# Attention and gated FFN block on eight cores: K and Q stacked by TensorE with a selection matrix in place of DMAs

## The chip, the cores and the metric

The kernel is one program that runs on all 8 NeuronCores of one Trainium2 chip. The metric is the device time of one execution in microseconds (us), taken on the slowest core. TensorE has a load path for its stationary operand (PEld) and a matrix path (PE); VectorE is DVE in the profile, ScalarE ACT, GpSimd POOL, and SyncE (SP) issues the DMAs.

## The reference

Four batches of 1024 tokens with 256 features pass one block: normalisation, causal attention with 16 heads of 16, normalisation and residual; then normalisation, a gated FFN with a Walsh-Hadamard transform of its 1024 hidden features, normalisation and residual.

```
x = x + ln(attn(ln(x)));   x = x + ln(ffn(ln(x)))
attn: q, k, v = x Wq', x Wk', x Wv';  softmax(causal(q k' / 4)) v;  out Wo' + bo
ffn:  silu(x W1') * (x W3') -> fwht along the 1024 features -> W2'
```

All is float32.

## The kernel before

Two cores share a batch: each takes every other token as a query (512 of them) and all 1024 tokens as keys. float32 operands are split into a high and a low part (`fp32r`) and a product is three matmuls: high by high, low by high, high by low. For the scores the three parts are stacked instead: `Ks` and `Qs` hold, for every pair of heads, 64 rows a head. Two rows carry the maxima (in Q) and ones (in K), three slots of 16 rows carry K high, K low, K high beside Q high, Q high, Q low. One 64-row matmul then gives a whole score, with the maximum taken off, and the two heads of a pair lie in the upper and lower half of the rows.

The projections leave K and Q in `kT` and `qT` (high and low), with other rows. `stack_heads` (L293) moves them: for each chunk c of tokens and each half m of the heads, 12 DMAs of 16 rows by four pairs, all issued by SyncE. Before this `clear_queries` (L682, ScalarE) clears Qs and `ones_in_keys` (L933, GpSimd) fills Ks with ones. The first scores of a unit wait for the 12 DMAs of their half (L439).

The work is cut into named units, and `STEP_ORDER` (L69) is one order written out by hand that every engine walks through, taking what is its own. B transposes normalised x, J projects K or Q (n from 0 to 7), P projects values, M computes a piece of scores to find the row maxima, X moves the maxima into Qs, C joins them, S computes scores of a step t, K masks them, V multiplies with the values, O and A transpose the output, W projects it, R is the residual, L transposes it, U and G are the FFN's hidden part, H and Tfly the Hadamard transform of W2, D, E, F the second product, Y and Q the outcome. Tw13, Two and Tw2 split late weights into high and low parts. N are keep-awake matmuls on a block of zeros.

There are eight units u of attention (two halves of the queries by four groups of heads). Steps S0 to S15 belong to the first half, S16 to S47 to the second. A piece M is one matmul group into two PSUM banks, then `reduce_maxima` (L787, VectorE, one reduction of 1024 elements a row). A step S is one matmul group, then `probabilities` (L605, ScalarE, exp). M, X, S, H, W, L, U and D take their banks from a ring of three pairs: a unit waits for the reader of the unit three before it (`wait_for_banks`, L420). J and P use banks 4 to 7, then 6 and 7.

On SyncE's queue the order is x, wk, wq, x, wv, keep, the stacks of chunk 0, w1 and w3, the stacks of chunk 1, wo, had, bias, xq, and w2 after four w13 parts are split (L324).

Of the kernel before, what the change touches and what calls it, by code (L numbers as in the profile page):

```python
# [22 lines left out]
P = 128  # L23
# [54 lines left out]
S8 K9 K10 M4.2 N12.1 N13.1  # L78
S9 M4.3 N14.2
S10 Tw13.7 M4.4 V7 M4.5 M4.6 K11 N15.3 K12 C4 V8 N16.1  # L80
# [62 lines left out]
def build():  # L143
# [11 lines left out]
    with es:  # L155
# [87 lines left out]
        def ring_reader(u):  # L243
# [6 lines left out]
            if kind == "X":  # L250
                return x_rows1, n + 1
# [847 lines left out]
```

## Time and profile before

| what | value |
|---|---|
| time, median of 2 runs | 161.52 us (160.56 to 162.49) |
| profiled execution | 161.67 us |
| span of its slowest core, core 5 | 160.1 us |
| spans of the cores | 155.9 to 160.1 us |
| busy: PE, DVE, POOL, ACT | 141.3, 108.3, 86.0, 83.9 us |
| PE instructions | 1395 |
| bytes moved on core 5 | 11.56 MB in 9158 packets |

The profiled execution lasts a little longer than its span, which goes from the first to the last instruction of a core. Busy times of engines overlap. A wait names the instruction that released it. The rows below are of core 5 unless they say otherwise.

### The profile page before, as it was taken

The numbers are of one execution on the slowest core, as the hardware profiler recorded it, in microseconds if no ns is written. First come the engines' busy times: TensorE is split into PE (matmuls) and PEld (weight loads), VectorE is DVE, ScalarE is ACT, GpSimd is POOL, SyncE is SP. The second block draws the span as 40 slices with busy tenths as digits, with TensorE's granted clock in tenths as the row PEclk, the third lists the DMA queues.
The fourth block names the chain that finished last, engine by engine and source line by source line (L and its number), as shares of the span: only waits on it lengthen the run. The fifth ranks groups of instructions, "written<-read, shape, count | busy, mean of one in ns | idle before, by whom it ended". The sixth has DMA issues, their size and how long they took to land.

```text
span 160.1 us, 4373 instructions; the slowest of 8 cores (155.9 to 160.1 us)
## 1 busy us (share of the span) xinstructions
PE 141.3 (88%) x1395; PEld 107.6 (67%) x1395; DVE 108.3 (68%) x215; ACT 83.9 (52%) x143; POOL 86.0 (54%) x141
## 2 busy tenths in 40 slices
PE   5959778989898999699989999899999998999960
PEld 1437757787654666486556755478679998899950
DVE  1869838969846996336999999941323795777343
ACT  5865342154479736446646747767982441353400
POOL 7838887103259984035969799323180185134520
PEclk9999999999999999779999999999999999999997
DMA  4652855499996679000000000000000000002002
GB/s 127 155 193 58 164 138 141 106 227 263 231 238 159 91 100 308 15 0 0 2 4 2 4 2 0 4 0 4 0 0 4 2 6 0 0 0 70 0 0 68
DMA packets 9158, 11.56 MB, mean 72 GB/s; under 512 B 1072, under 2 KB 7088, under 8 KB 9136
## 3 DMA queue, kind: packets, MB, share of 16 engines
q1 hardware_dynamic: 9136, 11.28, 29.1%
q8 instruction: 12, 0.20, 0.6%
q14 instruction: 10, 0.08, 0.2%
HBM read 6.03 MB, written 0.52 MB: 41 GB/s over the span
## 4 chain that ended last, share of the span: by engine, by line
PE 53%; DVE 23%; issue 11%; DMA 4%; ACT 3%; POOL 2%; SPq 2%; POOLq 0%; DVEq 0%; ACTq 0%
PE ps L345 21%; DVE mp L797 13%; PE ps L482 7%; PE ps L501 7%; DMA Pt<-wvT 4%; PE ps L570 4%; PE ps L448 4%; DVE mp L794 3%; PE ps L581 2%; PE ps L455 2%; PE ps L364 2%; DVE Qs L801 1%; PE ps L517 1%; POOL kT_lo L941 1%; SPq L288 1%
## 5 line engine op out<-in xcount | busy, mean ns | idle before, releaser
L610 ACT ACTIVATE Pt<-ps 128x1024 f32<-128x1024 f32 (+3 forms) x48 | 37.9, 810 | 17.5 <-PE ps L482 17.1
L797 DVE TENSOR_REDUCE mp<-ps 128x2 f32<-128x1024 f32 x32 | 38.1, 1219 | 0.9 <-PE ps L448 0.6
L990 POOL TENSOR_SCALAR_AFFINE_SELECT Pt<-Pt 128x256 f32<-128x256 f32 x32 | 13.4, 427 | 20.3 <-ACT Pt L610 19.9
L345 PE MATMUL ps<-wqkv_hi,w_hi 128*128 128x256 f32 x128 | 22.6, 289 | 0.2 <-issue 0.2
L501 PE MATMUL ps<-Pt,Vg 128*32 128x256 f32 (+3 forms) x384 | 22.6, 338 | 0.2
L482 PE MATMUL ps<-Qs,Ks 64*128 64x256 f32 (+3 forms) x192 | 20.5, 302 | 2.3 <-DVE Qs L801 0.8
L448 PE MATMUL ps<-Ks,Qs 64*128 64x512 f32 (+1 forms) x96 | 20.7, 426 | 1.7 <-DVE mp L797 1.2
L482 PEld LDWEIGHTS ps<-Qs,Ks 64*128 64x128 f32 x192 | 14.5, 185 | 9.6 <-issue 8.1
L345 PEld LDWEIGHTS ps<-wqkv_hi,w_hi 128*128 128x128 f32 x128 | 18.1, 191 | 0.8 <-issue 0.4
L941 POOL TENSOR_TENSOR kT_lo<-hid,kT_hi 128x256 fp32r<-128x256 f32 x16 | 12.2, 785 | 7.2 <-ACT kT_hi L603 7.1
L880 DVE SCALAR_TENSOR_TENSOR hid<-hid,ps 128x256 f32<-128x256 f32 x16 | 6.7, 420 | 13.8 <-ACT hid L661 13.8
L448 PEld LDWEIGHTS ps<-Ks,Qs 64*128 64x128 f32 x96 | 9.8, 187 | 6.1 <-issue 5.6
L501 PEld LDWEIGHTS ps<-Pt,Vg 128*32 128x32 f32 x384 | 9.5, 110 | 6.4 <-issue 3.2
L794 DVE TENSOR_REDUCE mp<-ps 128x4 f32<-128x1024 f32 x8 | 9.8, 1222 | 5.7 <-PE ps L455 5.7
L661 ACT ACTIVATE hid<-ps 128x256 f32<-128x256 f32 x16 | 6.2, 385 | 14.1 <-PE ps L345 14.1
L455 PEld LDWEIGHTS ps<-stairs,pick 64*128 64x128 f32 x128 | 12.1, 185 | 1.8 <-issue 1.4
L345 PE MATMUL ps<-wqkv_hi,w_lo 128*128 128x256 f32 x64 | 12.9, 283 | 0.0
L455 PE MATMUL ps<-stairs,pick 64*128 64x128 f32 x128 | 11.5, 245 | 1.3 <-issue 1.3
L938 POOL TENSOR_TENSOR rs<-ve,mhalf 128x2 f32<-128x2 f32 x10 | 7.0, 704 | 10.0 <-DVE ve L740 10.0
L941 POOL TENSOR_TENSOR xT_lo<-stage,xT_hi 128x512 fp32r<-128x512 f32 x4 | 5.1, 1286 | 12.2 <-ACT xT_hi L603 12.2
L941 POOL TENSOR_TENSOR w_lo<-stage,w_hi 128x512 fp32r<-128x512 f32 x8 | 10.1, 1275 | 0.4 <-ACT w_hi L603 0.3
L957 POOL TENSOR_TENSOR stage<-stage 128x256 f32<-128x256 f32 x12 | 8.5, 729 | 2.8 <-ACT stage L603 2.8
(111 smaller groups left out, 284.7 us busy)
## 6 DMA issues: line engine op xcount, KB each, us to landing
Ks<-kT_hi SPq DMA_DIRECT2D x16, 128.0 KB, 4.6
stage<-x SPq DMA_DIRECT2D x4, 256.0 KB, 4.8
Ks<-kT_lo SPq DMA_DIRECT2D x8, 128.0 KB, 4.2
Qs<-qT_hi SPq DMA_DIRECT2D x16, 64.0 KB, 3.2
stage<-w1T SPq DMA_DIRECT2D x1, 1024.0 KB, 7.2
stage<-w3T SPq DMA_DIRECT2D x1, 1024.0 KB, 11.4
stage<-w2T SPq DMA_DIRECT2D x1, 1024.0 KB, 12.9
Qs<-qT_lo SPq DMA_DIRECT2D x8, 64.0 KB, 2.5
```

Source lines behind the costliest of these rows:

```text
L345: mm = nc.tensor.matmul(dst, left(part[0], k), right(part[1], k), start=(n == 0), stop=(n == 3 * KC - 1))
L448: mm = nc.tensor.matmul(banks[:, half, at:at + w], Qs[rows, 2 * g + pp, i * P:(i + 1) * P], Ks[rows, 2 * g + pp, k0:k0 + w], start=True, s ...
L455: mm = nc.tensor.matmul(banks[:, half, to:to + P], pick[rows, part, :], stairs[rows, :], start=False, stop=(part == 1))
L482: mm = nc.tensor.matmul(banks[:, half, w * pp:w * (pp + 1)], Ks[rows, 2 * g + pp, kb * P:(kb + 1) * P], Qs[rows, 2 * g + pp, q0:q0 + w], s ...
L501: mm = nc.tensor.matmul(Vp[32 * h:32 * h + 32, q0:q0 + w], Vg[:, kb, HG * g + h, :], Pt[:, t % PBUF, h, 0:w], start=(t == FIRST[u]), stop= ...
L610: nc.scalar.activation(Pt[:, t % PBUF, :, 0:w].rearrange("p (a f) q -> p f a q", f=2), ring(("S", t))[:, :, 0:2 * w].rearrange("p f (a q) ...
L794: nc.vector.tensor_reduce(mp[:, :, slot].rearrange("p (a f) -> p f a", f=2), banks.rearrange("p f (a q) -> p f a q", a=2), AX.X, ALU.max, ...
L797: nc.vector.tensor_reduce(mp[:, 2 * pair:2 * pair + 2, slot], banks, AX.X, ALU.max, negate=True).then_inc(m_red, 1)
L938: nc.gpsimd.tensor_tensor(rs[:, at:at + count], ve[:, at:at + count], mhalf[:, 0:count], ALU.pow).then_inc(s_rs, 1)
L941: return nc.gpsimd.tensor_tensor(dst, src, hi.bitcast(F32), ALU.subtract)
L957: last = nc.gpsimd.tensor_tensor(dst[:, c], src[:, c], src[:, o], ALU.add)
L990: nc.gpsimd.affine_select(out=diagonal, in_=diagonal, compare_op=ALU.is_ge, fill=0.0, base=1, pattern=[[0, HG], [2, P // 2]], channel_mult ...
```

## The change

The DMAs of `stack_heads` are replaced by units I0 to I15, one for each of chunk, half, pair offset and K or Q. A unit is four matmuls of 64 rows: the stationary operand is a part of a 0/1 matrix `sel`, sent from the host, that puts each row of `kT` or `qT` into its rows of the stack; the high and the low part accumulate in PSUM. `stack_copy` (ScalarE) writes the result into Ks, with the ones added as a bias per partition, or into Qs. The columns of Wq and Wk are laid out so that a unit's rows belong to two pairs. I joins the ring of banks, whose rotation is 0, 4, 2 instead of 2, 4, 0. `clear_queries` and `ones_in_keys` go. All J but the first two now use banks 6 and 7, as all P do. The selection matrix lies where a late weight part comes, so two w13 parts wait for the last stack.

The order of SyncE's loads changes: `sel` behind wv, w1 and w3 without stacks around them, bias and xq behind w2. The masks on GpSimd are split, `pick_mask` and the ones of Vg become units k and o. `means` adds EPS for two tiles in one instruction. The order of the units is new from start to end, with 14 keep-awake matmuls in place of 37.

```diff
-B2 P0 P1 B3 J4 J5 M0.0 N0.1 M0.1 M0.2 M1.0 M1.1 J6 M1.2 C0 J7 X0 P2
-S0 K0 M2.0 M2.1 M2.2 K1 C1 C2
-S1 P3
-S2
-S3 Tw13.0 M3.0 M3.1 M3.2 N1.1 N2.1 X1 N3.1 C3 N4.1 N5.2 N6.1 X2 V0 V1
-S4 V2 K2 V3 K3 K4 K5 K6
-S5
-S6 N7.2 O0 Tw13.1
-S7 K7 Tw13.2 V4 Tw13.3 N8.1 N9.1 N10.2 N11.1 X3 K8 Tw13.4 Tw13.6 Tw13.5 M4.0 M4.1 V5 V6
...
-S17 V14 V15 K16 K17 M5.3 Two.0 N17.2 O2 H0 H1 O3 M5.4
+w2 s2 s3 n2 n3 l1 J0 l0 l2 c0 J1 J2 p2 p3 P0 B2 B3 I0 I1 J3 P1 I2
+k0 I3 o0 M0.0 J4 M0.1 M0.2 J5 J6 C0 C1 I4 M1.0 J7 I5 M1.1 M1.2 Tw13.0 Tw13.1 M2.0 P2 X0
+I6 K0 M2.1
+S0 K1 K2 N0.2 M2.2 I7 I8 I9 I10 M3.0
+S1 N1.2 N2.1
+S2 C2
+S3 I11 I12 M3.1 X1 K3 Tw13.2 Tw13.3 K4 K5 P3 I13 I14 M3.2 V0
+S4 X2
+S5 V1 V2 V3 M4.0 I15
+S6 O0 V4 K6 K7
+S7 M4.1
...
+S17 V14 V15 K16 K17 O2 M5.3 M5.4 H0 Tfly.3 H1 O3 M5.5
...
-            n = 2 * ((RING_AT[u] + 1) % 3)
+            n = (0, 4, 2)[RING_AT[u] % 3]
...
-            stack_heads(0)
             sp.wait_ge(l_T, 4)
...
-            stack_heads(1)
...
+            sp.wait_ge(w13_lo, 4)
+            sp.dma_start(fly_b, w2T.rearrange("(c p) n -> p c n", p=P)).then_inc(w2_in, 16)
             sp.dma_start(bias[:], bo.rearrange("(o n) -> o n", o=1).to_broadcast([P, D])).then_inc(bias_in, 16)
...
-                if g in (0, 2) and k == 0:
-                    pe.wait_ge(heads_in[half_q][g // 2], 16 * 12)
+                if k == 0:
+                    pe.wait_ge(stack_out, STACKS.index(("Q", half_q, g // 2, g % 2)) + 1)
...
+            def stack(n):
+                what, c, m, a = STACKS[n]
+                raw, width = (kT, CH) if what == "K" else (qT, QCH)
+                if n == 0:
+                    pe.wait_ge(picks_set, 1)
+                wait_for_banks(("I", n))
+                banks = ring(("I", n))
+                for h, ready in enumerate((proj_hi, proj_lo)):
+                    pe.wait_ge(ready, PROJECTIONS.index((what, c, m)) + 1)
+                    for half in range(2):
+                        rows = slice(64 * half, 64 * (half + 1))
+                        mm = nc.tensor.matmul(banks[:, half, 0:width], picks[rows, "KQ".index(what), h, a, :], raw[h][rows, c, m],
+                                              start=(h == 0), stop=(h == 1))
+                mm.then_inc(stack_full, 1)
...
+                    if n >= 6:
+                        act.wait_ge(stack_full, len(STACKS))
...
+            def stack_copy(n):
+                what, c, m, a = STACKS[n]
+                pairs, banks = slice(4 * m + 2 * a, 4 * m + 2 * a + 2), ring(("I", n))
+                act.wait_ge(stack_full, n + 1)
+                if what == "K":
+                    if n == 0:
+                        act.wait_ge(keys_one_set, 2)
+                    nc.scalar.activation(Ks[:, pairs, CH * c:CH * (c + 1)], banks, ACT.Identity, bias=keys_one[:]).then_inc(stack_out, 1)
+                else:
+                    copy(Qs[:, pairs, QCH * c:QCH * (c + 1)], banks[:, :, 0:QCH]).then_inc(stack_out, 1)
...
-                for i in range(count):
-                    dve.wait_ge(s_mv, n + i + 1)
-                    nc.vector.tensor_scalar(ve[:, at + i:at + i + 1], mv[:, at + i, 1:2], EPS, None, ALU.add).then_inc(s_ve, 1)
+                dve.wait_ge(s_mv, n + count)
+                nc.vector.tensor_scalar(ve[:, at:at + count], mv[:, at:at + count, 1], EPS, None, ALU.add).then_inc(s_ve, 1)
```

## Rows read from the trace of the kernel before

**Rows 1.** Spans of the cores: span, mean granted TensorE clock

```profile
core 2: 155.9 us, clock 0.997
...
core 5: 160.1 us, clock 0.984
```

**Rows 2.** Chain of waits, core 5: share of the span by engine

```profile
PE 53%; DVE 23%; issue 11%; DMA 4%; ACT 3%; POOL 2%; SPq 2%; POOLq 0%; DVEq 0%; ACTq 0%
```

**Rows 3.** Stretches, core 5: length; busy PE, PEld, DVE, ACT, POOL; clock; DMA

```profile
36.00:50.00 14.00, 12.90 (x159) 9.36 (x156) 9.17 (x12) 8.29 (x17) 6.41 (x15) 1.00 1.02 240
50.00:63.00 13.00, 12.02 (x158) 7.55 (x154) 12.59 (x14) 8.83 (x17) 10.75 (x16) 1.00 0.73 154
...
73.00:100.00 27.00, 25.89 (x308) 16.48 (x308) 25.48 (x43) 17.02 (x24) 23.37 (x39) 1.00 0.01 2
...
120.00:150.00 30.00, 29.31 (x240) 28.57 (x241) 20.41 (x60) 11.16 (x31) 10.92 (x15) 1.00 0.04 11
```

**Rows 4.** Timeline of core 5, issues of SyncE: start us, duration us

```profile
13.68 2.88 SPq L304 DMA_DIRECT2D Ks<-kT_hi  x4
...
53.15 0.38 SPq L325 DMA_DIRECT2D stage<-w2T  x1
```

**Rows 5.** Timeline of core 5, VectorE, 24 to 64 us

```profile
25.74 1.21 DVE L794 TENSOR_REDUCE mp<-ps 128x4 f32<-128x1024 f32 x1
...
36.98 2.35 DVE L797 TENSOR_REDUCE mp<-ps 128x2 f32<-128x1024 f32 x2
...
50.55 2.36 DVE L797 TENSOR_REDUCE mp<-ps 128x2 f32<-128x1024 f32 x2
...
62.19 0.69 DVE L801 CAST Qs<-ps 2x512 fp32r<-2x512 f32 x1
```

**Rows 6.** Timeline of core 5, TensorE, four matmuls of 512 columns

```profile
49.55 0.71 PE L448 MATMUL ps<-Ks,Qs 64*128 64x512 f32 x4
```

**Rows 7.** Groups by form, core 5: busy us, mean ns of one

```profile
L797 DVE TENSOR_REDUCE mp<-ps 128x2 f32<-128x1024 f32 x32 | 38.1, 1219 | 0.9 <-PE ps L448 0.6 <-PE ps L455 0.2
L610 ACT ACTIVATE Pt<-ps 128x1024 f32<-128x1024 f32 x24 | 24.1, 1023 | 9.6 <-PE ps L482 9.4
...
L364 PE MATMUL ps<-warm 128*128 128x256 bf16 x37 | 7.4, 283 | 0.4 <-DVE qT_lo L728 0.4
...
L728 DVE TENSOR_TENSOR qT_lo<-ps,qT_hi 128x256 fp32r<-128x256 f32 x8 | 3.3, 415 | 1.2 <-ACT qT_hi L603 0.9 <-issue 0.3
...
L740 DVE TENSOR_SCALAR ve<-mv 128x1 f32<-128x1 f32 x20 | 3.0, 154 | 0.3
...
L728 DVE TENSOR_TENSOR kT_lo<-ps,kT_hi 128x512 fp32r<-128x512 f32 x4 | 2.7, 684 | 1.3 <-ACT kT_hi L603 1.3
...
L603 ACT ACTIVATE Vg<-ps 128x512 f32<-128x512 f32 x4 | 2.4, 598 | 3.6 <-PE ps L345 3.6
```

**Rows 8.** DMA issues of the page: KB each, median us to landing

```profile
stage<-w3T SPq DMA_DIRECT2D x1, 1024.0 KB, 11.4
```

**Rows 9.** Stretch 62 to 70 us of all cores: core 2, then core 5

```profile
62.00:70.00 8.00, 7.94 (x80) 6.10 (x76) 3.75 (x7) 5.47 (x9) 2.21 (x4) 1.00 0.01 2
...
62.00:70.00 8.00, 6.47 (x63) 4.80 (x60) 3.71 (x6) 4.26 (x7) 0.96 (x4) 0.79 0.24 80
```

**Rows 10.** Chain of waits of core 5, 64 to 73 us: start, us

```profile
64.35 1.30 issue
```

**Rows 11.** Timeline of core 2, VectorE, around the Hadamard units

```profile
61.17 0.69 DVE L801 CAST Qs<-ps 2x512 fp32r<-2x512 f32 x1
...
68.98 0.21 DVE L824 RECIPROCAL rden<-ps 128x8 f32<-128x8 f32 x1 [2.59 <-PE ps L517]
```

**Rows 12.** One stretch of core 5 after the gap, columns as rows 3

```profile
67.00:68.00 1.00, 1.00 (x8) 0.50 (x5) 0.41 (x2) 0.45 (x1) 0.00 (x0) 0.50 0.07 16
```

**Rows 13.** Timeline of core 5, VectorE, at the end

```profile
153.98 0.43 DVE L731 BATCH_NORM_STATS2 st<-ps 128x6 f32<-128x256 f32 x1 [3.56 <-PE ps L570]
```

**Rows 14.** VectorE on tile Qs, core 3, 55 to 66 us: ns, start

```profile
L801 DVE CAST Qs<-ps x1: 689/689/689, 62.4 to 62.4; 2x512 fp32r<-2x512 f32 x1
```

More of the change, by code:

```diff
@@ L66 @@
 NV = S // 256
+STACKS = [(what, c, m, a) for c in range(NC) for m in range(2) for a in range(2) for what in "KQ"]
 STEP_ORDER = """
[L69 to L80 removed]
@@ new lines @@
+S6 O0 V4 K6 K7
+S7 M4.1
+S8 M4.2 Tw13.4 C3 V5
+S9 M4.3 K8 V6 V7 M4.4 K9 Tw13.6 Tw13.5 K10 Tw13.7 N3.2
+S10 M4.5 N4.1 K11 N5.1 N6.1 N7.1 X3
+S11 N8.1 O1 M4.6
+S12 C4 M5.0 V8 V9 V10
+S13 K12 K13 N9.1 M5.1 Two.0 V11 K14 X4
+S14 V12 K15 V13
+S15
+S16 Tfly.0 M5.2
+S17 V14 V15 K16 K17 O2 M5.3 M5.4 H0 Tfly.3 H1 O3 M5.5
+S18 M5.6 A0
+S19 K18 Tfly.2 M6.0 V16
+S20 Tfly.1 M6.1 V17 C5 K19 K20
+S21 Tfly.4 M6.2 M6.3 V18 V19 K21 Tfly.5
+S22 X5 V20
+S23 M6.4
+S24 M6.5 V21
+S25 M6.6 A1 K22 K23 V22 M7.0 K24 K25
@@ L135 @@
 PROJECTIONS = [(what, c, m) for c in range(NC) for m in range(2) for what in "KQ"]
-EARLY = [("J", n) for n in range(4)] + [u for u in ORDER if u[0] in "JP" and u not in (("P", 0), ("P", 1))]
-BANK_OF = {(kind, n): 6 + n % 2 for kind, n in EARLY}
-BANK_OF.update({("J", n): 4 + n for n in range(4)})
-BANK_OF["P", 0], BANK_OF["P", 1] = 0, 1
+EARLY = [u for u in ORDER if u[0] in "JP"]
+BANK_OF = {u: 6 + n % 2 for n, u in enumerate(u for u in EARLY if u not in (("J", 0), ("J", 1)))}
+BANK_OF["J", 0], BANK_OF["J", 1] = 4, 5
 def build():
@@ L251, in ring_reader @@
                 return x_rows1, n + 1
+            if kind == "I":
+                return stack_out, n + 1
             if kind == "H":
@@ L589, in _ @@
             warm_up(WARM_BETWEEN)
-            for n in range(4):
-                project(n)
-            step = {"N": keep_awake, "B": transpose_x, "J": project, "M": maxima, "X": maxima_to_rows, "P": project_values, "S": scores,
+            step = {"N": keep_awake, "I": stack, "B": transpose_x, "J": project, "M": maxima, "X": maxima_to_rows, "P": project_values, "S": scores,
                     "V": values, "O": output, "A": output_transposed, "W": project_output, "L": transpose_normed, "U": up, "H": hadamard}
@@ L906, in _ @@
             nc.vector.memset(mcat[:].bitcast(F32), 0.0).then_inc(mcat_zero, 1)
+            nc.vector.memset(keys_one[:], 0.0).then_inc(keys_zero, 1)
+            dve.wait_ge(keys_zero, 1)
+            for row in (0, 64):
+                nc.vector.memset(keys_one[row:row + 2], 1.0).then_inc(keys_one_set, 1)
             first_stats(0)
@@ L1087 @@
     }
+    sel = np.zeros((2, 2, 2, DH, 2, 2, 2, 2, P // 2), np.float32)
+    for head in range(2):
+        for d in range(DH):
+            for a in range(2):
+                for what, h, slots in ((0, 0, (0, 2)), (0, 1, (1,)), (1, 0, (0, 1)), (1, 1, (2,))):
+                    for slot in slots:
+                        sel[:, a, head, d, what, h, a, head, 2 + DH * slot + d] = 1
+    shared["sel"] = laid(sel.reshape(P, 8 * P))
     batches = np.asarray(L0_attn_x)
```

197 lines of the change are left out of this document (77 added, 120 removed).

## The prediction

> **What bounds the kernel now.** I read the cores first. The profiled execution took 161.67 us, 1.57 us more than the 160.1 us span of its slowest core, core 5; core 2 needs only 155.9 us [rows 1]. So there is a part that every core pays and a part that only some pay. The chain of waits comes next: matrix work is its largest share and the reductions of the maxima on VectorE (L797, L794) stand behind it [rows 2]. The stretches say where: from 50 to 63 us and from 73 to 100 us VectorE is busy 97% and 94% of the time, so there the 40 reductions set the pace; from 36 to 50 us VectorE and ScalarE both have gaps; from 120 us on TensorE is full and sets the pace [rows 3]. TensorE's busy share is no help before that, since it counts a matmul's latency too.
>
> Ahead of the first reduction stand the DMAs that stack K and Q. SyncE issues twelve for a half of the heads, the first at 13.68 us; the first four take 2.88 us to issue [rows 4], so all take some 8 us. The first scores go out after the last has landed; the first reduction starts at 25.74 us [rows 5].
>
> **The change, part by part.**
>
> *The stacking itself.* 48 DMAs go; 16 units of four 64-row matmuls come, eight for K (512 columns) and eight for Q (256 columns), and 16 ScalarE copies. Four 64-row matmuls of 512 columns take 0.71 us with their latency [rows 6]; I take 0.5 us of TensorE for a K unit and 0.3 us for a Q unit, since the next unit overlaps the drain: 6.4 us, at most 9.7 us if nothing overlaps (0.71 and 0.5). It is paid in stages that TensorE does not bound, and 23 of 37 keep-awake matmuls leave (200 ns of busy time each [rows 7]), 4.6 us. So I cost TensorE at nothing, and at 1.8 us to 5.1 us if it were the bound. The copies: a K copy reads 128x1024 from PSUM, the shape of the longest exponential, 1.02 us; a Q copy 128x512, as the copy of V, 0.60 us [rows 7]: 13.0 us on ScalarE, against two clears of Q that go. Those and the two memsets of Ks on GpSimd lie beside the first loads and the projections; I give nothing for them.
>
> *The start.* I lay rows end to end on core 5's clock. The order puts statistics and normalisation of the last x tiles ahead of the first low parts, so the last transposes end near 17.4 us. The selection matrix (512 KB) is issued behind the wvT load and I let it land near 14 us; ScalarE rounds it in about 1.0 us, before it is needed. First K and Q stack 17.4 to 18.2, projection J3 and the values P1 until 20.4, two more stacks until 21.15, first scores until 21.85: the first reduction starts at 22.0 us, 3.7 us sooner. If the matrix landed 2 us later, this would be 1 us later, as three copies stand behind it. From there VectorE is nearly without gaps: J4 to J7's low parts (two of K at 0.68 us, two of Q at 0.41 us), nine reductions of 1.22 us, one row copy of 0.69 us, about 1 us of waiting [rows 5, 7]. The ninth reduction (M2.2) ends at 36.85 us, against 39.33 us now [rows 5]: 2.5 us sooner. The wait of ScalarE for w1 and w3 does not bite: they are now issued at 17.6 us and by the 11.4 us that the later one takes now [rows 8] land at 29 us; ScalarE comes to them at 29.8 us.
>
> *The middle.* Here the lead is lost. From the end of X0's row copy, 33.8 us, ScalarE has in its queue before the exponential of S8: five K copies (5.1 us), five Q copies (3.0), the exponentials of S0 to S7 (5.7), two row copies (1.2), two weight parts (1.3), one V and one output copy (1.0): 17.3 us without a gap, and 0.8 us for hand-overs: 51.9 us. Scores and maxima share three pairs of banks with the stacks and wait for these copies, so M3.1 comes at 41.9 us, X2 near 47 us, M4.0 at 49.5 us. Now M4.0 starts at 50.55 us [rows 5], but with X3 and O0 behind it, which the new order has still ahead (1.2 us). From M4.0 VectorE needs nine reductions (11.0), X3 (0.7), O0 and O1 (1.0), the join (0.4) and some 0.6 of waiting until X4: 63.2 us, against 62.19 us now [rows 5]. I take +1.0 us. The ends: -2.5 us if the lead survives, +7 us if each of these copies stands in line with the score that waits for it.
>
> *The stall on some cores.* From 62 to 70 us core 5 has TensorE busy for 6.47 us at a granted clock of 0.79, core 2 for 7.94 us at 1.00 [rows 9]. Core 5's chain has 1.30 us there in which TensorE waits for nothing that the profile shows, in the middle of one group of matmuls [rows 10]. Of the eight cores the four with a DMA share of 0.13 or more in that stretch show such a gap, the four with 0.04 or less none; the two rows are one of each kind. What is still moving is w2, issued at 53.15 us behind 24 late stacks and four other loads [rows 4]. In the new kernel no stack stands ahead, and the wait for the fourth w13 part ends near 46 us, so w2 lands some 8 us earlier, away from here. From X4's row copy to the end core 5 needs 160.1 - 62.19 = 97.9 us, core 2 155.9 - 61.17 = 94.7 us [rows 1, 5, 11]: 3.2 us. I take all of it; the lower end is nothing, if the stall only moves.
>
> The Trainium skill (TensorE: Matmul & The Clock Gate, Why this matters for your kernels) says that a gap in TensorE's work throws it back to the slow clock. The trace agrees: after the gap core 5's granted clock falls from 1.00, which is 2.4 GHz, to 0.50, which is 1.2 GHz [rows 12]. The page speaks against this change, as keep-awake matmuls go; that is the fourth rival below.
>
> *The Hadamard stage.* On core 2 VectorE waits 2.59 us while the two Hadamard units run [rows 11]. The new order puts one more reduction (M5.4) ahead of them, 1.2 us of that gap, and VectorE is the bound afterwards [rows 3]: -1.2 us, between 0 and -2.6 us.
>
> *The tail.* Thirteen of the fourteen keep-awakes after S15 go, 0.12 to 0.2 us each, part of them in real gaps; `means` adds EPS for two tiles in one instruction, 0.15 us less on each of three chains that end late [rows 7]. I take -0.9 us, between 0 and -2.6 us. Moving the bias and xq loads behind w2 costs nothing: their reader R0 comes in the stage from 73 to 100 us, when both have long landed. The first outcome tiles (Y0) go behind the last hidden part, where VectorE is idle for 3.56 us before the end [rows 13]; they need about 3 us and are covered; without that cover they cost 1 us.
>
> The sum on core 5: 160.1 - 3.2 + 1.0 - 1.2 - 0.9 = 155.8 us. Core 3 reaches X4's row copy at 62.4 us, 0.2 us later than core 5 [rows 14], so the slowest is 156.0 us, and with 1.57 us around it **157.6 us**, 2.4% under the median of 161.52 us, from which the profiled execution differs by 0.15 us.
>
> The Trainium skill (ScalarE: Activation LUTs, What ACT_TABLE_LOAD costs) gives 93 ns more for an activation with a per-partition bias, as the K copies have. No row shows one; by the page five K copies in the ScalarE stretch would add 0.5 us.
>
> **The rivals.**
> 1. *The lead is kept.* For it: ScalarE was busy only 8.3 of 14 us from 36 to 50 us [rows 3], and w13 parts could move behind. Against it: the 17.3 us above have no gap to give. X4 then comes at 59.7 us instead of 63.2 us: 154.1 us.
> 2. *The stall and the slow clock stay.* The half-megabyte of weights still lands in the attention stage, only earlier. The term of 3.2 us goes: 160.8 us.
> 3. *Slower: ScalarE becomes the bound.* Place: the S0 to S8 stretch, where all ten copies stand ahead of exponentials in one queue. Price: if the rotation of three bank pairs lets no copy run beside a score, the 8.1 us of copies come on top of today's order, less the 1.0 us that I count: +7.1 us, 164.7 us, and past 164.75 us with the least other loss. It decides once S8's exponential starts after 58 us. Against it: before, ScalarE was idle 40% of that time.
> 4. *The clock falls.* With fewer keep-awakes a thin stretch of TensorE between 36 and 50 us drops to 1.2 GHz. A mean of 0.79 over 8 us is 3.4 us at the low clock [rows 9], and it cost core 5 about 1.9 us (3.2 less 1.30); over 14 us, half of it behind ScalarE, about 4 us: 161.6 us. Against it: the stacks give TensorE work there.
>
> That the change doesn't do what it says is hardly possible: the DMAs are gone from the program.
>
> **How the numbers follow.** Forecast 0.44, lead kept 0.20, stall stays 0.21, ScalarE bound 0.10, slow clock 0.05. A difference of 2% is about what a measurement of this kernel can tell; that is below 158.3 us or above 164.75 us. Faster: 0.30 of the forecast's 0.44, 0.19 of the first rival, 0.01 of the second: 0.50. Slower: 0.08 of the third, 0.02 of the others: 0.10. The rest, 0.40, is within 2%. The range reaches down past the first rival by its other ends (153.0 us) and up past the second and fourth (163.0 us); the forecast's own range is 155.6 to 159.6 us.
>
> **What would show it.** Right: first reduction near 22 us; ScalarE almost full from 34 to 52 us and S8's exponential near 52 us; X4's row copy near 63 us; no unexplained gap of TensorE over 0.7 us in any core between 60 and 72 us, spans of the cores within 1.5 us; one more reduction inside the Hadamard stage. Wrong: X4 before 61 us (the lead is kept) or after 65 us (ScalarE binds), a core with a granted clock under 0.98, or a first reduction after 24 us.

## The result and the profile after

The changed kernel takes 163.67 us (median of 11 runs, 162.76 to 165.56); the kernel before, beside it on the same chip, 162.26 us. The ratio is 1.020 [1.014, 1.026]: slower, by about 2%. It leaves out disturbed executions, of which the kernel before had more, so it is not the quotient of the medians (1.009). The forecast of 157.6 us was wrong, and so was its range, which ended at 163.0 us.

The profiled execution took 164.54 us. Spans and granted clocks of four of its cores, to set beside [rows 1]:

```profile
core 0: 159.6 us, clock 0.985
...
core 2: 163.0 us, clock 0.959
...
core 5: 161.1 us, clock 0.973
...
core 7: 161.7 us, clock 0.959
```

No core is fast any more as core 2 was (155.9 us), and all eight have a granted clock under 0.99. The page's clock by fortieths of the span (core 2, tenths of full speed) and the chain of waits say where; the chain, of core 2 too, stands against [rows 2], which is of core 5:

```profile
PEclk9996999999999999999999995599999999999996
...
PE 71%; issue 7%; DVE 6%; ACT 6%; DMA 5%; SPq 1%; DVEq 1%; POOLq 0%; POOL 0%; ACTq 0%
```

The first 6 and the 55 are a dip near 14 us and one from 98 to 105 us; the kernel before ends at a low clock too. VectorE's share of the chain fell from 23% to 6%, TensorE's rose from 53% to 71%: it is now TensorE's queue that the rest waits for. The stretches of core 5, columns as in [rows 3]:

```profile
12.00:16.00 4.00, 3.90 (x14) 3.33 (x14) 3.25 (x13) 2.65 (x5) 3.05 (x4) 0.57 0.08 30
36.00:50.00 14.00, 12.16 (x133) 9.42 (x131) 8.61 (x8) 12.38 (x19) 7.32 (x11) 1.00 0.00 1
50.00:63.00 13.00, 12.48 (x169) 8.42 (x167) 10.73 (x14) 9.66 (x18) 8.16 (x14) 1.00 0.48 132
62.00:70.00 8.00, 7.55 (x115) 5.00 (x113) 5.75 (x9) 6.11 (x10) 4.60 (x9) 1.00 0.01 2
73.00:100.00 27.00, 24.34 (x279) 15.70 (x278) 23.58 (x38) 16.46 (x23) 20.70 (x37) 0.96 0.01 3
```

Three things are to be seen. From 36 to 50 us ScalarE rose from 8.29 to 12.38 us and VectorE fell to 8.61 us, so the reductions wait longer there. From 62 to 70 us, where [rows 9] had 0.79, the clock is 1.00: the stall is gone, as on all eight cores. From 73 to 100 us the clock is under 1, which it was not before. VectorE's timeline on core 5 has the milestones of [rows 5]; a bracket is the wait ahead of an instruction and what released it:

```profile
22.71 0.42 DVE L732 TENSOR_TENSOR qT_lo<-ps,qT_hi 128x256 fp32r<-128x256 f32 x1 [1.06 <-ACT qT_hi L603]
24.15 1.23 DVE L797 TENSOR_REDUCE mp<-ps 128x4 f32<-128x1024 f32 x1 [1.01 <-PE ps L442]
26.43 0.69 DVE L732 TENSOR_TENSOR kT_lo<-ps,kT_hi 128x512 fp32r<-128x512 f32 x1 [1.05 <-ACT kT_hi L603]
...
38.27 1.23 DVE L800 TENSOR_REDUCE mp<-ps 128x2 f32<-128x1024 f32 x1 [0.49 <-PE ps L442]
41.70 1.23 DVE L797 TENSOR_REDUCE mp<-ps 128x4 f32<-128x1024 f32 x1 [2.21 <-PE ps L442]
44.91 1.23 DVE L800 TENSOR_REDUCE mp<-ps 128x2 f32<-128x1024 f32 x1 [1.98 <-PE ps L442]
...
65.87 0.69 DVE L804 CAST Qs<-ps 2x512 fp32r<-2x512 f32 x1
```

| core 5, us | before | forecast | after |
|---|---|---|---|
| first reduction starts | 25.74 | 22.0 | 24.15 |
| ninth reduction (M2.2) ends | 39.33 | 36.85 | 39.50 |
| from there to X4's row copy | 22.9 | 26.35 | 26.4 |
| X4's row copy starts | 62.19 | 63.2 | 65.87 |
| from there to the end | 97.9 | 92.6 | 95.2 |
| span | 160.1 | 155.8 | 161.1 |

So the middle came out as priced, the start is 2.65 us late, the back half is 2.63 us long, and the slowest core is 1.9 us behind core 5 and not 0.2.

The costs of the new operations, groups by form on core 5:

```profile
L700 ACT ACTIVATE Ks<-ps,keys_one 128x1024 fp32r<-128x1024 f32 x8 | 8.9, 1109 | 0.3 <-PE ps L456 0.2
...
L603 ACT ACTIVATE Qs<-ps 128x512 fp32r<-128x512 f32 x8 | 4.7, 591 | 0.3 <-PE ps L456 0.3
```

A Q copy costs what I took (0.591 against 0.60 us). A K copy takes 1.109 us where I took 1.02. The Trainium skill (ScalarE: Activation LUTs, What ACT_TABLE_LOAD costs) gives 93 ns more for such a bias; the trace agrees to within 7 ns (1109 against 1023 ns for the exponential of the same shape in [rows 7], 86 ns more).

### The profile page after: what moved, and what is told of

It is laid out like the page before. It is cut to its first block, busy times and chain, and to the rows that moved or that the text cites. A ratio compares the mean times of both kernels' runs of the same rounds, so it can differ in the third digit from the quotient of the medians.

```text
span 163.0 us, 4437 instructions; the slowest of 8 cores (159.2 to 163.0 us)
## 1 busy us (share of the span) xinstructions
PE 146.3 (90%) x1436; PEld 112.9 (69%) x1436; DVE 108.1 (66%) x208; ACT 92.6 (57%) x158; POOL 78.3 (48%) x139
## 4 chain that ended last, share of the span: by engine, by line
PE 71%; issue 7%; DVE 6%; ACT 6%; DMA 5%; SPq 1%; DVEq 1%; POOLq 0%; POOL 0%; ACTq 0%
PE ps L339 26%; PE ps L484 9%; PE ps L503 9%; PE ps L435 7%; PE ps L572 7%; DMA Pt<-wqT 5%; PE ps L456 4%; PE ps L442 3%; ACT Pt L610 3%; PE ps L583 2%; DVE mp L800 2%; PE ps L519 2%; DVE mp L797 1%; DVE Vg L818 1%; DVE Qs L804 1%
## 5 line engine op out<-in xcount | busy, mean ns | idle before, releaser
L484 PE MATMUL ps<-Qs,Ks 64*128 64x256 f32 (+3 forms) x192 | 21.7, 311 | 3.6 <-DVE mp L797 1.2
L484 PEld LDWEIGHTS ps<-Qs,Ks 64*128 64x128 f32 x192 | 15.3, 192 | 12.7 <-issue 12.2
L937 POOL TENSOR_TENSOR kT_lo<-hid,kT_hi 128x256 fp32r<-128x256 f32 x16 | 11.5, 744 | 18.7 <-ACT kT_hi L603 18.7
L339 PEld LDWEIGHTS ps<-wqkv_hi,w_lo 128*128 128x128 f32 x64 | 9.9, 191 | 0.0
```

The lines of the kernel that those rows point to most:

```text
L339: mm = nc.tensor.matmul(dst, left(part[0], k), right(part[1], k), start=(n == 0), stop=(n == 3 * KC - 1))
L484: mm = nc.tensor.matmul(banks[:, half, w * pp:w * (pp + 1)], Ks[rows, 2 * g + pp, kb * P:(kb + 1) * P], Qs[rows, 2 * g + pp, q0:q0 + w], s ...
L937: return nc.gpsimd.tensor_tensor(dst, src, hi.bitcast(F32), ALU.subtract)
```

## The experiments

The kernel of e2 is the base of e5 to e8, of f1 to f3, and of all g and h; the others go out from the changed kernel, f4 from the kernel before. Medians over the eight cores of each profiled execution, in us; where two medians stand, the second is of the kernel before on the same chip, and a ratio only where there is one. "X4" is the start of X4's row copy:

| run | time, before | ratio | first reduction | X4 | X4 to end | spans |
|---|---|---|---|---|---|---|
| before | 161.5 | | 25.1 | 61.95 | 95.4 | 155.9 to 160.1 |
| after | 163.7, 162.3 | 1.020 [1.014, 1.026] | 22.9 | 64.6 | 95.2 | 159.2 to 163.0 |
| e1_table | 164.0, 162.5 | 1.023 [1.006, 1.040] | 23.2 | 64.9 | 95.2 | 158.9 to 163.0 |
| e2_awake | 161.3, 162.5 | 1.008 [1.000, 1.016] | 23.2 | 64.9 | 93.6 | 157.9 to 159.1 |
| e3_selwait | 164.5, 162.5 | 1.025 [0.980, 1.069] | 23.5 | 65.2 | 95.7 | 158.8 to 163.4 |
| e4_qdve | 164.7, 162.5 | 1.026 [1.003, 1.048] | 23.3 | 65.3 | 95.8 | 159.1 to 162.8 |
| e5_m3first | 165.6, 162.4 | | 23.1 | 68.1 | 93.6 | 160.3 to 163.6 |
| e6_dma1 | 166.2, 162.4 | | 23.3 | 67.1 | 93.2 | 155.5 to 164.4 |
| e7_start | 161.0, 162.4 | | 23.7 | 65.4 | 93.3 | 157.5 to 159.5 |
| e8_late_w2 | 161.7, 162.4 | | 23.5 | 65.1 | 93.8 | 158.5 to 159.8 |
| f1_m0first | 164.3, 161.4 | 1.016 [1.008, 1.025] | 22.4 | 67.8 | 93.6 | 160.1 to 162.5 |
| f2_w2mid | 160.7, 161.4 | 1.008 [1.002, 1.013] | 23.1 | 64.8 | 93.6 | 158.0 to 159.2 |
| f3_hybrid | 162.6, 161.4 | 1.015 [1.009, 1.021] | 24.1 | 65.6 | 93.4 | 157.5 to 160.3 |
| f4_before_no_n19 | 161.4, 161.4 | 1.003 [0.994, 1.012] | 24.9 | 61.5 | 95.1 | 155.6 to 161.4 |
| g1_p1late | 162.1, 162.3 | 1.020 [1.013, 1.026] | 23.0 | 66.0 | 93.6 | 158.9 to 160.5 |
| g2_p12late | 165.0, 162.3 | 1.037 [1.029, 1.044] | 22.8 | 68.6 | 93.6 | 161.8 to 163.9 |
| g3_double | 164.8, 162.3 | 1.036 [1.030, 1.042] | 24.6 | 68.0 | 93.5 | 161.0 to 163.1 |
| g4_p1start | 161.6, 162.3 | 1.017 [1.011, 1.023] | 22.9 | 65.9 | 93.3 | 158.7 to 160.1 |
| h1_extra | 165.5, 159.5 | 1.046 [1.016, 1.076] | 22.8 | 65.7 | 93.6 | 157.6 to 163.6 |
| h2_extra_late | 161.5, 159.5 | 1.014 [1.006, 1.022] | 22.8 | 64.5 | 93.6 | 157.8 to 159.7 |

### The clock near 100 us: e2, f4

```diff
 e2: -S27 ... R0.2 V26         +S27 ... R0.2 V26 N10.4
     -S28 M7.2 M7.3            +S28 N11.4 M7.2 M7.3
 f4: -... M7.1 M7.2 N19.3      +... M7.1 M7.2
```

> The changed kernel with eight keep-awake matmuls put back between V26 and M7.2, where TensorE is idle for some 1.9 us in three gaps ahead of the fall of the granted clock near 97 us. Theory A (the fall comes from these gaps and costs time behind 97 us): no core has a granted clock under 0.95 between 94 and 106 us, the last reduction comes 1 us sooner, spans of cores without another fall 158.2 us. Rival 1 (VectorE sets the pace there, the clock costs nothing): the clock stays up, and the spans stay at 159.6 us within 0.3 us. Rival 2 (the gaps are not what lowers the clock): the clock falls all the same.

> The kernel before with the three keep-awakes behind M7.2 (N19) taken out and nothing else. Theory A (these three are what holds the clock there): the granted clock falls to 0.50 near 95 us on the cores and the spans grow by 1 to 3 us. Rival (the gaps in the changed kernel come from its new order of M7, scores and residual parts, and the keep-awakes only fill them): the clock of the kernel before stays over 0.98 until 150 us, spans within 0.5 us of the kernel before.

On core 0 of the changed kernel two stretches (columns as in [rows 3]) and TensorE's timeline in the first of them show the fall and what was ahead of it:

```profile
92.00:96.00 4.00, 2.46 (x31) 1.58 (x32) 3.97 (x6) 1.41 (x2) 2.27 (x5) 1.00 0.02 4
96.00:100.00 4.00, 4.00 (x42) 2.60 (x42) 3.42 (x11) 2.81 (x4) 2.53 (x5) 0.61 0.00 2
```

```profile
92.08 0.47 PE L484 MATMUL ps<-Qs,Ks 64*128 64x192 f32 x4 [0.42 <-ACT Pt L610]
...
94.31 0.44 PE L484 MATMUL ps<-Qs,Ks 64*128 64x128 f32 x4 [0.76 <-DVE mp L797]
...
95.44 0.84 PE L484 MATMUL ps<-Qs,Ks 64*128 64x64 f32 x8 [0.69 <-DVE mp L800]
```

TensorE waits three times for VectorE or ScalarE and is busy 2.46 of 4 us; then its clock falls, on every core, to 0.50: the fall comes between 96.5 and 98.5 us and lasts 3.3 to 3.5 us, on cores 2 and 7 6.8 us. With eight keep-awakes in these waits, core 0 of e2:

```profile
92.00:96.00 4.00, 3.31 (x46) 2.25 (x44) 3.97 (x6) 2.43 (x3) 2.41 (x5) 1.00 0.02 4
96.00:100.00 4.00, 4.00 (x56) 2.90 (x55) 3.77 (x11) 3.47 (x5) 2.74 (x5) 1.00 0.01 2
```

VectorE is as busy as in the row above (3.97 us), the clock stays at 1.00, and all cores run from X4 to the end in 93.5 to 93.7 us: 1.1 to 2.5 us less a core. The two cores of e3 and e4 whose clock happened not to fall show 93.7 and 93.8. In f4 the three keep-awakes that the kernel before had there are gone, and its clock stays up: the new order makes these gaps, the lost keep-awakes only leave them bare.

### The late first reduction: e1, e3, e7

```diff
 e1: +act.wait_ge(warm_set, 1); copy(table[:], warm[:, 0:1])      # first on ScalarE
 e3: +sp.wait_ge(w_in[1], 16)                                     # ahead of sel's load
 e7: -s3 n2 n3 l1 J0 l0 l2 c0 J1 J2 p2 p3 P0
     +s3 n2 l1 J0 n3 l0 p2 l2 c0 J1 J2 p3 P0                      # with e1's edit
```

> The changed kernel with one more activation of ScalarE, a one-column copy of the warm tile, ahead of its first weight rounding. Theory A (the table load of 1.28 us now stands on the path behind the wkT load, since the clears of Q that used to cover it are gone): the load runs near 2 us, the first reduction of the cores with an early wkT comes at 21.7 us instead of 22.8 us, X4's row copy at 63.3 us instead of 64.5 us, spans about 1.1 us shorter. Rival (another operand is late next, such as GpSimd's low part of wk or the low part of x): the load moves, but the first reduction gains less than 0.4 us and the time does not change.

> The changed kernel with the load of the selection matrix issued only once wkT has landed. Theory A (512 KB more among the first loads delay wkT, on some cores by 1 to 2 us, and TensorE then starts at the slow clock): wkT takes 5 to 6 us on every core instead of 5.6 to 7.2 us, the first reductions of the cores lie within 0.8 us instead of 2.5 us, no core has a slow clock between 10 and 18 us, and the slowest core gains 1 to 2 us. Rival (wkT is late for another reason): the spread stays at 1.3 us or more. If the matrix itself is late then, its rounding starts after 13.5 us and the first reductions do not gain.

> The changed kernel with the keep-awakes of e2_awake, the early table load of e1_table, and another order of the start: GpSimd's rstd of the third x tile ahead of its low part of wv, and VectorE's low part of J0 ahead of the last normalisation. Theory A (the first reduction waits for the chain wv landing, low part of wv on GpSimd, rstd, normalisation, last transposes, low part of K, first stack; so the table load alone gave nothing): the first reduction comes at 21.5 to 22.0 us on cores with an early wkT instead of 22.7 to 22.9 us, and the spans fall by as much. Rival (another chain is late next, such as the rounding of the selection matrix or the transposes of the last x tile): less than 0.3 us.

ScalarE's timeline in the changed kernel (core 5) has a table load between the landing of wkT and the first rounding; e1 (core 4) has it long before; the third fence is VectorE in e1:

```profile
8.23 1.28 ACT L603 ACT_TABLE_LOAD   x1 [8.23 <-DMA Pt<-wkT]
```

```profile
1.81 1.28 ACT L604 ACT_TABLE_LOAD   x1 [1.81 <-DVE warm L911]
```

```profile
22.86 1.23 DVE L800 TENSOR_REDUCE mp<-ps 128x4 f32<-128x1024 f32 x1 [1.26 <-PE ps L443]
```

The load left ScalarE's path, and the first reduction stayed at 22.86 us (22.72 to 22.87 on cores 0, 1, 3, 4 and 6 of the changed kernel). Nor does the selection matrix set it: with its load held back the cores still lie 2.1 us apart, and wkT still takes 4.3 to 7.2 us to land. e7 did not bring the first reduction forward: its two earliest cores have it at 22.56 and 22.67 us, the median is 23.7 us. It took 0.3 us off the way from X4 to the end (93.3 against 93.6 us), for a reason that was not isolated. What did come out of e1 and e3 is which cores are late: cores 2, 5 and 7 of the changed kernel, those with a late wkT (7.2, 6.1 and 6.4 us, the others 4.7 to 5.6), and they also show the clock of the row at 12 to 16 us above.

### What X0 waits for: f1, g1, g2, g4, g3

```diff
 f1: -I0 I1 J3 P1 I2 k0 I3 o0 M0.0 J4 M0.1 M0.2    +I0 I1 k0 o0 J3 M0.0 P1 M0.1 I2 I3 J4 M0.2
 g1: -J3 P1 I2 ... M2.0 P2 X0 ... S1 N1.2 N2.1     +J3 I2 ... M2.0 P1 X0 ... S1 P2
 g2: P1 behind S1, P2 behind S2 C2                 g4: g1 with e7's start
 g3: -for h in (0, 1)                              +for h in (0, 1, 0, 1)[2 * c:]   # matmuls of I0 to I7 twice
```

> The changed kernel with the keep-awakes of e2_awake, and the first maxima (M0.0, M0.1) moved ahead of the values P1 and the stacks I2 and I3 on TensorE. Theory A (the first reduction is late because TensorE does J3, P1 and two more stacks first; VectorE is idle for 3 of the 5 us from 20 us on): the first reduction comes at 20.6 to 21.6 us on the cores that now have 22.7 to 23.4 us, X0's row copy 0.5 to 1 us sooner, and the spans fall by 0.5 to 1 us. Rival (the units behind are only pushed back, and what X0 and the middle wait for, the stacks and the projections, comes no sooner): the first reduction moves, X0 and X4 stay within 0.3 us or come later.

> The changed kernel with the keep-awakes of e2_awake; the values P1 (1.45 us of TensorE) leave the place ahead of the second pair of stacks, P1 takes the place of P2, and P2 goes behind the scores S1. Theory A (TensorE is the bound from 18.8 to 35 us, so the stacks' 3.6 us count there in full): the ninth reduction starts 1.2 to 1.6 us sooner, near 35.7 us where e2_awake has 37.3 us, X0's row copy near 33.3 us; of that X4 keeps 0.5 to 1.5 us. Rival (VectorE, busy 95% from 25 to 36 us, is the bound): first reduction sooner by 1.4 us, ninth by less than 0.5 us.

> As g1_p1late, but P1 goes behind S1 and P2 behind S2, so that 2.9 us of TensorE leave the stretch ahead of X0. Theory A (TensorE is the bound until X0): X0's row copy comes 2 to 2.9 us sooner than the 34.7 us of e2_awake; if the middle is then longer by the same, X4 stays. Rival (VectorE is the bound): as g1_p1late, X0 within 0.4 us of it.

> g1_p1late with the early table load and the order of the start of e7_start. Theory A: the two gains add up (with the end of the projections no longer behind P1, the start's chain decides): X0 0.3 to 0.8 us sooner than in g1_p1late, spans 156.5 to 158 us, time 159 to 160 us. Rival: no more than g1_p1late.

> The changed kernel with the keep-awakes of e2_awake, the four matmuls of each of the first eight stacks issued twice into the same banks (the second time writes the same values). Theory A (TensorE is the bound there): six stacks stand ahead of X0, so X0's row copy comes some 2.5 us later than the 11.5 us behind the first reduction plus 0.9 us for that reduction itself, X0 near 37.3 us in all. Rival (another engine is the bound): X0 later by less than 1 us.

f1 brought the first reduction to 22.38 us but X0's row copy to 37.6 us, 2.9 us later: the reductions behind the first had to wait. g1 took a unit of 1.45 us of matrix work out of TensorE's queue, and the next stack then waits (core 0, TensorE):

```profile
20.98 0.50 PE L456 MATMUL ps<-kT_hi,w_hi 64*128 64x512 f32 x2 [0.84 <-DVE w_lo L732]
```

It waits for VectorE's low parts of the last x tiles, which hold the pair of banks that the stack needs. X0 comes at 34.5 us (34.7 in e2), so 1.45 us less of TensorE's work gained 0.2 us, and the middle is 1.3 us longer; g2 gains 0.4 us at X0 and pays more (X4 at 68.6 us, the clock down between 34 and 45 us on all cores). g4 added the 0.3 us of e7 and 0.1 us at X0. But TensorE is not idle cover either: with the first eight stacks twice as long, g3 has, on VectorE's timeline of core 0,

```profile
24.85 1.23 DVE L798 TENSOR_REDUCE mp<-ps 128x4 f32<-128x1024 f32 x1 [2.59 <-PE ps L442]
...
37.11 0.69 DVE L805 CAST Qs<-ps 2x512 fp32r<-2x512 f32 x1
```

1.4 us more to the first reduction and 2.2 us more to X0 than e2, medians of the cores. So TensorE sets the start, and the chain through VectorE and ScalarE is about as late behind it: taking from one alone gives nearly nothing, adding to TensorE costs in full.

### The middle: e4, e5, e6, f3

```diff
 e4: Q stacks 9, 11, 13, 15 copied by nc.vector.tensor_copy, not by ScalarE
 e5: -M2.2 I7 I8 I9 I10 M3.0    S1 N1.2 N2.1        +M2.2 I7 M3.0 I8 I9    S1 N1.2 N2.1 I10
 e6: I8 to I15 out; stack_heads(1) by SyncE ahead of w2, the second halves of Qs and Ks cleared first
 f3: e6 with the layout of Wq and Wk of the kernel before, so stacks of 128 rows and a sel of 1 MB; w2 behind S8's exponential, bias and xq later
```

> The changed kernel with the last four Q stacks (I9, I11, I13, I15) copied out of the banks by VectorE instead of ScalarE. Theory A (the copies fill ScalarE from 34 to 52 us, and its busy time sets when the scores and maxima behind it go): 2.4 us leave ScalarE there, the exponential of S8 and M4.0 come 1.2 to 2 us sooner, X4's row copy 1 to 2 us sooner. Rival (the order in which stacks and maxima take turns in the three bank pairs sets the pace, whoever copies): M3.0, M3.1 and X4 move by less than 0.4 us, or later by the 0.4 to 0.6 us of each copy on VectorE.

> The changed kernel with the keep-awakes of e2_awake and one change of order: M3.0 goes ahead of the stacks I8 to I10 instead of behind them. Theory A (not the busy time of ScalarE but the order sets the middle: a unit waits until the reader of the unit three places before it in the bank pairs is done, so four stacks ahead of M3.0 and two ahead of M3.1 make VectorE wait 2.2 and 2.0 us): M3.0 starts 1 to 1.7 us sooner after X0's row copy than the 6.0 us it takes in the changed kernel; X4's row copy, now 30.2 us behind X0's, comes 0.5 to 1.5 us sooner. Rival 1 (the sum of stacks, scores and copies through three bank pairs is what counts, in any order): M3.0 moves, but M4.0 and X4 stay within 0.4 us. Rival 2 (ScalarE's queue): as rival 1.

> The changed kernel with the keep-awakes of e2_awake, the first eight stacks by TensorE as in the change, the last eight (second half of the tokens) by 24 DMAs as in the kernel before, issued behind the had load; Q's second half is cleared by ScalarE and K's second half set by GpSimd. Theory A (the stacks I8 to I15 in the middle take turns in the bank pairs and cost the middle about 3 us): without them X4's row copy comes 2 to 3.5 us sooner behind X0's than 30.2 us, and the spans fall to about 156 us. Rival (the DMAs are late or collide again, and M4.0 waits for them, or w2 behind them lands in the stage near 65 us and stalls TensorE on some cores): X4 gains less than 1 us, or single cores lose 2 to 3 us behind X4.

> As e6_dma1 (first eight stacks by TensorE, last eight by 24 DMAs, keep-awakes of e2_awake), with the weights laid out as in the kernel before, so that both ways of stacking write the same rows: the selection matrix is twice as wide (1 MB, two roundings' time on ScalarE) and the stacks contract 128 rows. The w2 load waits for S8's exponential, bias and xq for the last w13 part, so that the code packets of TensorE that e6_dma1 shows at 47 and 64.5 us on its undisturbed cores do not lie behind loads. Theory A (the stacks in the middle cost 2.6 us, and the stall of e6_dma1 was a code packet behind loads): X4's row copy comes 27.5 to 28 us behind X0's on all cores, no gap of TensorE over 0.7 us without a releaser, spans 155.5 to 157.5 us, time 157.5 to 159.5 us. Rival (the stacking DMAs disturb TensorE wherever they lie): gaps and low clock on half of the cores again, spans up to 164 us. If the larger matrix lands late, the first reduction comes up to 1.5 us later.

My price for the middle rested on a full ScalarE. Stretches of 19 us around S0 to S8, first the changed kernel, then e4 (core 0 of both):

```profile
33.00:52.00 19.00, 16.99 (x196) 12.76 (x194) 12.37 (x13) 16.52 (x25) 8.41 (x14) 1.00 0.14 35
```

```profile
33.40:52.40 19.00, 16.88 (x195) 12.87 (x194) 14.13 (x16) 14.77 (x21) 8.42 (x14) 1.00 0.13 41
```

ScalarE has 1.75 us less to do in e4, and yet from X0's row copy to X4's it takes 30.56 us against 30.15 us; M3.0 and M3.1 come as far behind X0 as before. The four copies went to VectorE, busy 14.13 us instead of 12.37 and so not full either. So ScalarE's busy time does not set the middle. What does is in the chain of waits: in these 19 us of the changed kernel no step of it is ScalarE's, and its largest line is the stacks' own matmuls on TensorE (L456). These are all their steps on the chain of core 0 (start, us):

```profile
17.80 0.92 PE ps L456 x8
...
21.20 0.89 PE ps L456 x8
...
27.67 0.66 PE ps L456 x4
...
29.87 0.43 PE ps L456 x4
...
34.13 0.55 PE ps L456 x4
...
38.42 1.11 PE ps L456 x8
...
42.14 0.92 PE ps L456 x8
...
50.31 0.51 PE ps L456 x4
```

2.9 us stand ahead of X0 and 3.1 us in the middle; the other cores show the same steps within 0.1 us. e5 put the reduction M3.0 ahead of three stacks and lost: 31.9 us on the cores whose clock stayed up, and a fall of the clock between 38 and 52 us on the other five. e6 took the last eight stacks out of the banks altogether; its second half of K and Q holds the heads in another order, so that part of its output differs, not its amount of work. VectorE's timeline of core 1, the row copies of X0 and X4:

```profile
34.74 0.69 DVE L824 CAST Qs<-ps 2x512 fp32r<-2x512 f32 x1
...
62.40 0.69 DVE L824 CAST Qs<-ps 2x512 fp32r<-2x512 f32 x1
```

27.66 us instead of 30.15: the stacks in the middle cost 2.5 us. On this core's chain 0.96 us of stack matmuls are left in the middle where the changed kernel has 3.1, so by the chains some 2.1 of the 2.5 us are TensorE's own time for them. How much of the rest is the wait for the pairs of banks, of which the changed kernel's TensorE shows one of 0.42 us at 38.42 us, was not isolated. Cores 1, 2 and 6 of e6 reach 155.5 to 155.9 us. But on cores 0, 3, 5 and 7 the stall is back (TensorE, core 0), with a low clock from 40 to 48 us ahead of it and from 58 to 68 us behind it, and they need 163.5 to 164.4 us:

```profile
58.64 0.44 PE L521 MATMUL ps<-Pt,Vg 128*32 128x64 f32 x8 [2.94 <-issue]
```

f3 keeps both away in part (X0 to X4 in 28.4 us on two cores, no gap from 56 to 72 us), but six cores lose the clock between 41 and 49 us, and its start is later (first reduction at 24.1 us): 1.5% slower than before.

### The stall: e8, f2, h1, h2

```diff
 e8: -sp.wait_ge(w13_lo, 4)     +sp.wait_ge(w13_lo, 5)                        # w2 later
 f2: +sp.wait_ge(m_red, MAXIMA.index((4, 0)) + 1)                             # w2 behind M4.0
 h1: +sp.dma_start(spare, w2T).then_inc(extra_in, 16)                         # a second MB ahead of w2
 h2: the same copy behind w2, xq and a fifth w13 part
```

> The changed kernel with the keep-awakes of e2_awake, and the w2 load issued one weight part later, near 57 us instead of 48 us, so that it moves in the stretch from 57 to 66 us. Theory A (a load in flight in that stretch makes some cores stall with no cause that the profile shows, as on four cores of the kernel before): some cores show a gap of TensorE of 0.7 us or more between 60 and 72 us without a releaser and a granted clock under 0.9 behind it, and their time from X4's row copy to the end is 2 to 3 us over the others' 93.7 us. Rival (the stall came from what else moved there, the late stacks and loads together): no such gap, all cores within 0.4 us of 93.7 us, unless the Hadamard unit has to wait for w2 itself.

> The changed kernel with the keep-awakes of e2_awake, and the loads of w2, bias and xq held back until the first reduction of M4 is done, near 52 us (48 us in e2_awake, 57 us in e8_late_w2, neither of which shows a stall). Theory A (the stall is TensorE waiting for its own code: a 16 KB packet of the instruction queue, wanted near 53.5 us, lies behind the loads and lands only when they end; in the kernel before it landed at 58.5 to 61 us on the four cores without a gap and at 62 to 63 us on the four with one): the packet lands at 60.5 to 63 us, and cores on which it lands after about 62 us show a gap of TensorE of 0.7 to 3 us without a releaser. Rival (loads in flight slow the stage by themselves): e8_late_w2 would have shown it; nothing here either, all cores 93.5 to 93.9 us from X4's row copy to the end.

> The changed kernel with the keep-awakes of e2_awake and one more transfer of 1 MB (w2 from one place of the main memory to another, read by nobody) issued just ahead of the w2 load at 48 us. Theory A (the packet of the instruction queue that TensorE wants near 53.5 us lies behind the transfers queued before it): it lands when they have moved, at 60 to 65 us instead of 55 to 58.5 us, and where it lands after some 62 us TensorE has a gap of 0.5 to 4 us without a releaser and a granted clock of 0.50 behind it, on several cores, spans 160 to 165 us. Rival (loads in flight do nothing by themselves, and the packet does not wait for them): the packet stays at 55 to 58.5 us, no gap, spans of e2_awake.

> As h1_extra, but the extra transfer is issued near 57 us, behind the packet wanted at 53.5 us. Theory A (order in the queue decides): the packet lands at 55 to 58.5 us as in e2_awake, no gap of TensorE over 0.5 us without a releaser between 56 and 72 us, although as many bytes move up to 64 us; spans 158 to 159.5 us. Rival (bytes in flight near 60 us stall TensorE, whatever the order): gaps as in h1_extra.

w2's load moved into the old place of the stall (e8, f2) stalls nothing. What the stalled cores have in common is in the list of DMA queues: a queue called "instruction" moves one packet of 0.02 MB. The kernel before, microsecond 63 to 64 on core 5, which stalls, and 58 to 59 on core 7, which does not:

```profile
q8 instruction: 1, 0.02, 6.8%
...
q8 instruction: 1, 0.02, 6.1%
```

In the two profiles of the kernel before and f4 (16 cores) the packet comes between 58.0 and 62.0 us on the cores without a gap and between 62.0 and 63.5 on those with one. h1 makes it late on purpose, by one more load in the queues ahead of it; one DMA row of its core 0 (60 to 61 us), two stretches and TensorE's timeline:

```profile
q8 instruction: 1, 0.02, 6.0%
```

```profile
62.00:64.00 2.00, 0.56 (x10) 0.36 (x10) 0.86 (x1) 0.42 (x1) 0.73 (x3) 1.00 0.87 216
...
66.00:68.00 2.00, 2.00 (x22) 0.82 (x20) 0.93 (x2) 1.03 (x3) 1.57 (x2) 0.50 0.04 8
```

```profile
63.44 0.42 PE L507 MATMUL ps<-Pt,Vg 128*32 128x128 f32 x6 [1.65 <-issue]
```

TensorE does almost nothing for 2 us and waits for nothing that the program wrote; behind it the clock is 0.50, and the span 163.6 us. Cores 0, 3 and 4 have the gap (1.65, 1.65 and 0.83 us): those on which the packet starts 1.3 us or more behind X3's row copy. On the other five it starts from 1.2 us ahead of it to 0.6 us behind it, without a gap. The clock time of 62 us that I had expected as the border is not it; the place in the program is. The packet also fixes the end of the gap: on all fifteen cores that stop here (four each of the kernel before, f4 and e6, three of h1) TensorE starts again 1.25 to 1.60 us after the packet's end, while the gaps themselves last 0.48 to 4.05 us. (On core 5 of e6 the profile puts the wait down to GpSimd; the delay is the same.) h2 moves the same bytes behind the packet, at about the same time, and has no gap. So what stalls is the order in the queues, not the traffic. That the packet holds TensorE's next instructions is argued, from the name of its queue and from this fixed delay.

## Why the prediction was wrong

- **TensorE's price, the step that failed first.** "So I cost TensorE at nothing": the stacks were to be paid in stages that TensorE does not bound, since in the old order VectorE did. In the new order TensorE bounds the start and much of the middle. On the chain of core 0 every step from 22.1 to 36.9 us is TensorE's or an issue, and the stacks stand on it with 2.9 us ahead of X0 and 3.1 us behind it. The four stacks ahead of the first reduction (1.8 us) are in the forecast's start; the other 4.2 us are nowhere in its sum. Taking the late stacks away gave 2.5 us back (e6); making the first eight twice as long cost 2.2 us at X0 (g3).
- **The start.** "The ninth reduction (M2.2) ends at 36.85 us" came to 39.50 us. I laid rows end to end, TensorE's up to the first reduction and VectorE's from there on. On the five cores with an early wkT the ninth ends at 38.07 to 38.21 us: 0.8 us of the miss was there at the first reduction, and 0.5 us among the reductions, which wait for TensorE: core 5's waits shown above are more than the 1 us that I gave them. In which hand-overs the 0.8 us lie was not isolated. The other 1.3 us on core 5 go with its late wkT. Why a late load of 256 KB costs 1.3 to 2.4 us at the first reduction is open: e3 did not remove it. Against the kernel before, the lead at the ninth reduction is -0.2 us on core 5 and 0.5 us at the median of the cores, not 2.5 us, though the first reduction comes 1.6 and 2.2 us sooner.
- **The middle: the size right, by luck, the reason wrong.** The forecast gave 3.5 us more from the ninth reduction to X4, and 3.5 us were lost; but not to ScalarE's queue, as e4 shows. The late stacks cost 2.5 us of it (e6), some 2.1 of them, by the chains, as TensorE's own matmuls; the other 1 us was not isolated. The sign "X4 after 65 us (ScalarE binds)" came, 65.87 us on core 5, and did not mean that. Since the forecast had set this loss against a lead that hardly came, the kernel is 2.6 us later at X4 (median of the cores).
- **The stall: gone, as forecast, for a reason that was only near.** The gap is gone on every core; that 97.9 us became only 95.2 on core 5 is the two steps below. Not w2 in flight stalls TensorE (e8, f2), but a packet of the instruction queue behind loads like it (h1, h2). The forecast also started from a profile with four stalled cores: the kernel before has executions down to 159.09 us, while the fastest of the changed kernel took 162.76 us, so the 3.2 us can hardly be there to be won each time.
- **The Hadamard stage and the tail: half right.** With the clock held (e2) the back half takes 93.6 us, against 94.7 on core 2 before and 92.6 in the forecast: 1.1 of 2.1 us exist. From the last exponential to the end e2 takes 40.8 us (core 0) and core 2 before 41.6 us, 0.8 us less where the tail was given 0.9; so some 0.3 us came ahead of it, where the Hadamard stage was given 1.2.
- **The clock: the rival that I gave 0.05.** It fell as the fourth rival says, but from about 97 us on and not from 36 to 50, and cost 1.1 to 2.5 us on every core (e2), 1.6 us on core 5. I had counted 73 to 100 us as a stage that VectorE bounds, so that TensorE's gaps there cost nothing: [rows 3] show TensorE busy 25.89 of 27 us, but that row holds the old order. The Trainium skill (TensorE: Matmul & The Clock Gate, Why this matters for your kernels) says that gaps throw TensorE back to the slow clock; I cited it for 36 to 50 us, and there the clock stayed at 1.00 in this version. e5, f3 and g2, with another order, lose the clock in or next to that place.
- **The slowest core.** 0.2 us were added for the spread; it was 1.9 us, the late start of core 2 and its longer time at the low clock.

Together on core 5: 2.65 us from the start and 2.63 us from the back half (1.6 of them the clock) are 5.3 us, 155.8 + 5.3 = 161.1 us as measured; with the 1.9 us of core 2 and 1.54 us outside the span this is the 164.54 us of the profiled execution.

No version was shown to beat the kernel before. The best, e2, e7 and f2, take 160.7 to 161.3 us. By the medians of the table that is 0.4 to 0.9% less than the kernel before, by the ratios of e2 and f2 0.8% more, so they are about level with it: the back half gains what the middle loses.

## What to carry to other kernels

When DMAs are replaced by work on the engines, ask which engine will bound each stage in the new order, and do not leave an engine's new work out of the sum because another engine bounded the stage before. Test a start laid end to end by asking which second chain is nearly as late. When an order of work changes, look for the new gaps of TensorE in every stage, also where another engine sets the pace, and put a few keep-awake matmuls there before anything else is judged. A gap of TensorE that waits for nothing in the program may be its instructions on their way: look for the "instruction" queue in the list of DMA queues, and at which loads were queued ahead of it.

## What the runs showed of the hardware that was not expected

- An "instruction" queue moves packets of 0.02 MB while the kernel runs, and loads queued ahead make them late. A late one stopped TensorE for 0.48 to 1.86 us in the kernel before and f4, 0.83 to 1.65 us in h1, and 2.13 to 4.05 us in e6, each time until 1.25 to 1.60 us after the packet's end; in h1 the clock was 0.50 after the gaps of 1.65 us. That the packet is TensorE's code is argued from the queue's name and this delay; that its lateness goes with the gap, and that a load ahead of it makes the gap while the same load behind it does not, is shown.
- Three waits of 0.42, 0.76 and 0.69 us within 4 us (core 0) were followed by a clock of 0.50 for 3.5 us; with eight keep-awakes among them it stayed at 1.00.
- The changed kernel loses the clock at 12 to 16 us on cores 2, 5 and 7 alone, those whose wkT lands late (6.1 to 7.2 us against 4.7 to 5.6).
